# A two-layer graph-attention kernel: the second layer's node update written into a full table of node rows by an adding scatter, instead of gathered later from a compact table

### Which function is being tuned?

```python
h = maximum(layernorm(x), 0)
h = gat_conv(h, W1, al1, ar1, residual=False)   # a node without an incoming edge gets 0
h = gat_conv(h, W2, al2, ar2, residual=True)
x = x + h
#   gat_conv: feat = h @ W; softmax over the edges of each dst of leaky_relu(el[src] + er[dst]);
#             elu(segment_sum(feat[src] * a, dst) (+ h))
h = maximum(layernorm(x), 0)
hid = relu(concat(h[src], h[dst], edge_attr) @ mW1 + mb1)
agg = segment_sum(hid @ mW2 + mb2, src)
x = x + h + relu(concat(h, agg) @ uW1 + ub1) @ uW2 + ub2
```

### What was edited?

A table `Xfull` in DRAM gets one row for every node and, behind those, a spare row for every edge (62,848 rows of 1 KB). During the sort, ScalarE's queue issues eleven DRAM-to-DRAM copies that fill it from `x`. Layer 2 no longer gathers rows of `x` and no longer adds them on VectorE: GpSimd scatters each tile of 128 output rows into `Xfull` with a transfer that adds, an edge that ends its node's run into the node's row, any other edge into its own spare row. The messages gather rows of `Xfull` by node number, without the lookups in `end_of`, the gathers from `x` and the second gathers from `X1`. The update loads its tiles from `Xfull` and gathers nothing from `X1`; its gathers from `GS` stay. Core of the diff:

```diff
...
 PAD_KEY = NODE_TILES * P - 1
 assert PAD_KEY >= N_NODES
 NO_ROW = EDGES
+SPARE_ROW = PAD_KEY + 1
+FULL_ROWS = SPARE_ROW + EDGES
+COPIES = 10
 G = 256
 GT = G // P
 GROUPS = EDGES // G
...
     by_src = dram("by_src", [EDGES + 1, ROW], I32)
     end_of = dram("end_of", [P * NODE_TILES, 1], I32)
     H1 = dram("H1", [EDGES + 1, D], F32)
-    X1 = dram("X1", [EDGES + 1, D], F32)
+    Xfull = dram("Xfull", [FULL_ROWS, D], F32)
     GS = dram("GS", [EDGES, HIDDEN], F32)
 
     with ctx:
...
         ub2r = sb("ub2r", [P, D])
         end_d = sb("end_d", [P, NODE_TILES], I32)
         end_s = sb("end_s", [P, NODE_TILES], I32)
-        ends = sb("ends", [P, TILES, 3], I32)
+        ends = sb("ends", [P, TILES, 2], I32)
+        own_dst = sb("own_dst", [P, TILES], I32)
+        spare = sb("spare", [P, TILES], I32)
+        put = sb("put", [P, TILES], I32)
+        copied = sem("x_copied")
 
         def reached(v, n):
 
...
                     pool.memset(tri[:, :], 1.0)
                     pool.memset(trilow[:, :], 1.0)
                     pool.memset(headsel[:, :, :], 1.0)
+                    pool.iota(spare[:, :], pattern=[[P, TILES]], base=0, channel_multiplier=1)
                     pool.iota(iota_t[:, :], pattern=[[1, NODE_TILES]], base=0, channel_multiplier=0,
                               allow_small_or_imprecise_dtypes=True)
                     pool.drain()
...
                     sp.wait_ge(table_up, 1)
                     sp.dma_start(end_of.rearrange("(p n) o -> p (n o)", p=P), end_d[:, :]).then_inc(table_up, 16)
                     sp.wait_ge(table_up, 17)
-                    sp.wait_ge(z_out, 64)
+                    sp.wait_ge(z_out, 48)
+
+                @block.scalar
+                def _(act):
+                    each = N_NODES // COPIES
+                    for k in range(COPIES):
+                        act.dma_start(Xfull[k * each:(k + 1) * each, :], x[k * each:(k + 1) * each, :]).then_inc(copied, 16)
+                    act.dma_start(Xfull[N_NODES:FULL_ROWS, :], x[0:FULL_ROWS - N_NODES, :]).then_inc(copied, 16)
 
 
 
...
             first_layer = layer == 1
             w = w1 if first_layer else w2
             wal, war = (wa[:, 2 * (layer - 1), :, :], wa[:, 2 * layer - 1, :, :])
-            n_in = 2 if first_layer else 3
+            n_in = 2
 
             SLOTS = UN if first_layer else 2 * UN
             TURN = 6 if first_layer else 3
...
 
                         def store(g, s, i):
                             sp.wait_ge(res_made, g + 1)
-                            sp.dma_start(target[bass.ds(g * G, G), :].rearrange("(j p) d -> p j d", p=P), res[:, s, :, :]).then_inc(stored[s], 16)
+                            sp.dma_start(H1[bass.ds(g * G, G), :].rearrange("(j p) d -> p j d", p=P), res[:, s, :, :]).then_inc(stored[s], 16)
 
                         if first_layer:
                             pipelined(sp, [(load_rows, 0), (load_keys, TURN - 2), (store, TURN + 7)], GROUPS, SLOTS)
-                        else:
-                            pipelined(sp, [(store, TURN + 7)], GROUPS, SLOTS)
-                        for s in range(SLOTS):
-                            sp.wait_ge(stored[s], 16 * len(range(s, GROUPS, SLOTS)))
+                            for s in range(SLOTS):
+                                sp.wait_ge(stored[s], 16 * len(range(s, GROUPS, SLOTS)))
 
                     @block.gpsimd
                     def _(pool):
...
                                 pool.sem_inc(apart, 1)
                             for j in range(GT):
                                 for q in range(n_in):
-                                    source = x if first_layer or q == 2 else H1
+                                    source = x if first_layer else H1
                                     pool.indirect_dma_start(
                                         out=xin[:, s, j, q, :], out_offset=None, in_=source,
                                         in_offset=bass.IndirectOffsetOnAxis(ap=idx[:, s, j, q:q + 1], axis=0)).then_inc(x_in[s], 16)
...
                                             out=found[:, s, j, q:q + 1], out_offset=None, in_=end_of,
                                             in_offset=bass.IndirectOffsetOnAxis(ap=flat[:, s, j, q:q + 1], axis=0)).then_inc(found_in[s], 16)
 
-                        pipelined(pool, [(gathers, 0)], GROUPS, SLOTS)
+                        def scatter(g, s, i):
+                            pool.wait_ge(res_made, g + 1)
+                            pool.sem_inc(apart, 1)
+                            for j in range(GT):
+                                pool.indirect_dma_start(
+                                    out=Xfull, out_offset=bass.IndirectOffsetOnAxis(ap=put_g[:, s, j:j + 1], axis=0),
+                                    in_=res[:, s, j, :], in_offset=None,
+                                    bounds_check=FULL_ROWS - 1, oob_is_err=True, compute_op=ALU.add).then_inc(stored[s], 16)
+
+                        if first_layer:
+                            pipelined(pool, [(gathers, 0)], GROUPS, SLOTS)
+                        else:
+                            pool.wait_ge(copied, 16 * (COPIES + 1))
+                            pool.sem_inc(apart, 1)
+                            pipelined(pool, [(gathers, 0), (scatter, TURN + 7)], GROUPS, SLOTS)
+                            for s in range(SLOTS):
+                                pool.wait_ge(stored[s], 16 * GT * len(range(s, GROUPS, SLOTS)))
 
                     @block.vector
                     def _(dve):
...
                                     dve.wait_ge(found_in[s], 16 * GT * 2 * i)
 
                                 dve.tensor_scalar(idx[:, s, :, 0:2], rows[:, s, :, :], float(N_NODES - 1), None, ALU.min)
+                                dve.tensor_copy(own_dst[:, bass.ds(g * GT, GT)], rows[:, s, :, 1])
                                 dve.tensor_scalar(parts[:, s, :, :, 0], rows[:, s, :, :], 7, None, ALU.arith_shift_right)
                                 dve.tensor_scalar(parts[:, s, :, :, 1], rows[:, s, :, :], P - 1, None, ALU.bitwise_and)
                             else:
-                                dve.tensor_copy(idx[:, s, :, :], ends[:, bass.ds(g * GT, GT), :]).then_inc(idx_made, 1)
+                                dve.tensor_copy(idx[:, s, :, :], ends[:, bass.ds(g * GT, GT), 0:2]).then_inc(idx_made, 1)
 
                         def join_parts(g, s, i):
                             dve.scalar_tensor_tensor(flat[:, s, :, :], parts[:, s, :, :, 1], float(NODE_TILES),
...
 
                             dve.wait_ge(found_in[s], 16 * GT * 2 * (i + 1))
                             dve.tensor_copy(ends[:, bass.ds(g * GT, GT), 0:2], found[:, s, :, :])
-                            dve.tensor_copy(ends[:, bass.ds(g * GT, GT), 2:3], idx[:, s, :, 1:2])
 
                         def stats(g, s, i):
                             dve.wait_ge(x_in[s], 16 * GT * n_in * (i + 1))
...
 
                             dve.wait_ge(exp_made, g + 1)
                             if reached(i, 1):
-                                dve.wait_ge(stored[s], 16 * i)
-                            ins = dve.scalar_tensor_tensor(res[:, s, :, :], exp_r[:, :, :], -1.0, r[:, s % 2, :, :], ALU.add, ALU.max)
-                            if first_layer:
-                                ins.then_inc(res_made, 1)
-
-                        def add_x(g, s, i):
-                            dve.tensor_tensor(res[:, s, :, :], res[:, s, :, :], xin[:, s, :, 2, :], ALU.add).then_inc(res_made, 1)
+                                dve.wait_ge(stored[s], (16 if first_layer else 16 * GT) * i)
+                            if not first_layer:
+                                dve.tensor_copy(put_g[:, s, :], put[:, bass.ds(g * GT, GT)])
+                            dve.scalar_tensor_tensor(res[:, s, :, :], exp_r[:, :, :], -1.0, r[:, s % 2, :, :], ALU.add, ALU.max).then_inc(res_made, 1)
 
                         def drain():
                             dve.drain()
...
                         dve.memset(top[:, :, :], 0.0)
                         dve.memset(den[:, :, :], 0.0)
                         dve.memset(acc[:, :, :, :], 0.0)
+                        if not first_layer:
+
+                            dve.tensor_tensor(at_end[:, :], ends[:, :, 1], spare[:, :], ALU.is_equal)
+                            dve.tensor_scalar(spare[:, :], spare[:, :], float(SPARE_ROW), None, ALU.add)
+                            dve.drain()
+                            dve.tensor_tensor(own_dst[:, :], own_dst[:, :], spare[:, :], ALU.subtract)
+                            dve.drain()
+                            dve.tensor_tensor(own_dst[:, :], own_dst[:, :], at_end[:, :], ALU.mult)
+                            dve.drain()
+                            dve.tensor_tensor(put[:, :], own_dst[:, :], spare[:, :], ALU.add)
                         dve.drain()
 
                         if first_layer:
...
```

(81 more changed lines are left out.)

### What does the profiler show before the change?

How to read it: one execution, slowest core, us unless ns; L and a number is a source line. 1 busy time by engine, 2 the same in 40 slices (tenths; PEclk the granted TensorE clock), 3 DMA queues, 4 the chain that set the end, 5 groups by cost and what they waited for, 6 DMA issues and landing times. The chain is left out here.

```text
span 3667.1 us, 67290 instructions
## 1 busy us (share of the span) xinstructions
PE 3301.0 (90%) x19146; PEld 2548.3 (69%) x19146; DVE 2929.0 (80%) x8585; ACT 1864.9 (51%) x3759; POOL 2571.2 (70%) x2403
## 2 busy tenths in 40 slices
PE   3799658899969999669999997999999999999999
PEld 0355324444435545359999997899999999999998
DVE  7899648888858877747666664889899999898998
ACT  0366448888724434324444443555555555555554
POOL 2266577777448888377777771888787878787875
PEclk8999868888878888779999999999999999999999
DMA  2000012222223433223222232333333333333332
GB/s 61 4 4 4 9 53 76 76 75 76 59 81 112 112 109 112 68 56 88 86 86 81 86 86 67 98 101 101 100 100 100 100 101 104 99 100 100 103 100 75
DMA packets 312116, 293.92 MB, mean 80 GB/s; under 512 B 126182, under 2 KB 262079, under 8 KB 312029
## 3 DMA queue, kind: packets, MB, share of 16 engines
q1 hardware_dynamic: 204381, 162.15, 14.2%
q0 software_dynamic: 107648, 130.77, 13.3%
HBM read 317.09 MB, written 104.86 MB: 115 GB/s over the span
## 5 line engine op out<-in xcount | busy, mean ns | idle before, releaser
L1221 POOL DMA_INDIRECT u_xt<-X,u_idx x391 | 395.1, 1010 | 213.4 <-issue 114.8
L1230 POOL DMA_INDIRECT u_gb<-GS,u_idx x391 | 447.4, 1144 | 119.0 <-issue 108.3
L1341 ACT ACTIVATE u_xn<-u_xt,u_nmr,u_rstd 128x256 f32<-128x256 f32 x391 | 214.1, 594 | 396.7 <-DVE u_nmr L1271 390.2
L563 POOL DMA_INDIRECT g_xin<-in_x,g_idx x300 | 319.1, 1064 | 105.2 <-issue 90.2
L563 POOL DMA_INDIRECT g_xin<-H,g_idx x200 | 248.7, 1244 | 131.6 <-DVE g_idx L590 71.2
L801 PE MATMUL g_F_ps<-g_hT,w 128*128 128x256 f32 x800 | 297.1, 536 | 28.0 <-ACT g_hT L738 27.8
L1289 DVE SCALAR_TENSOR_TENSOR u_uT_lo<-u_uT_ps,u_uT_hi 128x512 fp32r<-128x512 f32 x391 | 251.5, 685 | 72.8 <-ACT u_uT_hi L1347 72.3
L917 POOL DMA_INDIRECT m_found<-end_of,m_flat x200 | 191.0, 955 | 127.3 <-issue 50.6
L1321 ACT ACTIVATE u_gb<-ub1r 128x512 f32<-128x512 f32 x391 | 225.5, 624 | 91.8 <-DVE u_ua L1301 81.3
L1347 ACT ACTIVATE u_uT_hi<-u_uT_ps 128x512 fp32r<-128x512 f32 x391 | 212.8, 596 | 109.8 <-PE u_uT_ps L1379 104.4
L1368 PE MATMUL u_U_ps<-uw_hi,u_hT_lo 128*128 128x512 f32 x782 | 262.5, 417 | 6.5 <-DVE u_hT_lo L1283 6.5
(11 more groups left out here) (213 smaller groups left out, 9038.0 us busy)
## 6 DMA issues: line engine op xcount, KB each, us to landing
u_xt<-in_x SPq DMA_DIRECT2D x195, 256.0 KB
out_dram<-u_ot SPq DMA_DIRECT2D x195, 256.0 KB
GS<-m_gs SPq DMA_DIRECT2D x50, 512.0 KB, 4.1
H<-g_res SPq DMA_DIRECT2D x50, 256.0 KB, 2.2
X<-g_res SPq DMA_DIRECT2D x50, 256.0 KB, 2.1
u_xt<-X,u_idx POOLq DMA_INDIRECT x391
u_gb<-GS,u_idx POOLq DMA_INDIRECT x391
g_xin<-in_x,g_idx POOLq DMA_INDIRECT x300, 2.8
```

The source lines that it names most:

```text
L563: pool.indirect_dma_start(out=xin[:, s, j, q, :], out_offset=None, in_=source, in_offset=bass.IndirectOffsetOnAxis(ap=idx[:, s, j, q:q + 1 ...
L1221: pool.indirect_dma_start(out=xt[:, s, j, :], out_offset=None, in_=X1, in_offset=bass.IndirectOffsetOnAxis(ap=idx[:, s, 0, j:j + 1], axis= ...
L1230: pool.indirect_dma_start(out=gb[:, s, j, :], out_offset=None, in_=GS, in_offset=bass.IndirectOffsetOnAxis(ap=idx[:, s, 1, j:j + 1], axis= ...
L1341: last = act.activation(xn[:, s % 2, j, :], xt[:, s, j, :], ACT.Identity, scale=rstd[:, j:j + 1], bias=nmr[:, j:j + 1])
```

### How long did it take before?

| | before |
|---|---|
| time, median (us) | 3665.72 |
| profiled span (us) | 3667.1 |
| PE / VectorE (DVE) / ScalarE (ACT) / POOL busy (us) | 3301.0 / 2929.0 / 1864.9 / 2571.2 |
| sort, about (us from the start) | 0 to 440 |
| layer 1, about | 440 to 1040 |
| layer 2, about | 1040 to 1510 |
| messages, about | 1540 to 2210 |
| update, about | 2210 to 3667 |
| DMA, 30 to 60 us, the weights' loads (GB/s) | 123 |
| PE busy of the 100 us from 1480 to 1580 (us) | 48.33 |

### What was predicted before the run?

PE was taken to bound the messages and update, GpSimd's queue layer 2. Sum: 3666 - 16 (messages, update) - 10 (layer 2) + 10 (copy) = 3650 us, range 3590 to 3745; within 2% had 0.73.

### Faster or slower?

The kernel now needs 2.4% more time.

The changed kernel takes 3756.18 us (two runs, 3748.73 and 3763.63) against 3665.72 us: the ratio is 1.0243, with a 95% interval from 1.0191 to 1.0296. The profiled span is 3761.9 us against 3667.1 us.

The account below looks back on a forecast made before the run.

Parts of the forecast that it names:

- the copy was priced at 10 us: Copy beside the sort: 64 MB at 123 GB/s takes 523 us; the sort's small scatters land later, mostly hidden; adds 10 us.
- The prediction's counter-case: Sort's second pass some 120 us later, through held ScalarE or queued small writes: 3770 us; slower by over 2% had 0.17.
- 26 were forecast: Gains outside the copy: 16 us in the messages and the update, 10 us in layer 2.
- their term: Start of the messages: first group skips a lookup and second gather, some ten transfers of about 1.2 us; 12 us gained.
- The step from "ends well before layer 2" to "costs little": Copy during the sort: done well ahead of layer 2, beside transfers using 3% of the DMA engines, so only 10 us added.
- Layer 2 was forecast 10 us faster: Layer 2, GpSimd's queue: 0.3 us a group, 15 us in all, less 5 us for landing last scatters and preparing indices.
- The price of the new transfer: Layer 2's scatter: priced at the sort's plain scatter, 964 ns, against 1238 ns for the gather that goes.
- The messages and the update were forecast 16 us faster: Stage starts, where PE idles: 12 us at the first group of messages and 4 us at the start of the update.

### Why was the prediction wrong?

**The main cause.** The forecast was 3650 us, a little faster; the kernel took 3756 us because the copy that fills the full node table delays the weights' loads. Both start at about 23 us. The weights landed at 234 us instead of 43 us, and all engines meet behind the work on them, so the sort's second pass began 127.8 us later (266.9 us instead of 139.1). With nothing but the copy added to the kernel before, the time was 3796.37 us, 129.5 us up, with the second pass 128.9 us later and every later stage within 2 us of what it was.

**The step that failed: the copy was priced at 10 us.** The prediction held that the copy would be done before layer 2 needs it and would meanwhile cost only a later landing of the small writes in the sort's second pass, beside transfers that use 3% of the DMA engines. It was done in time, at about 226 us. But the 3% is the share from 240 to 440 us, behind the weights' loads, and the 123 GB/s taken for the copy's rate is a mean over 30 to 60 us, though the loads had ended at 43 us. What else is on the DMA engines when the copy starts was not asked: from 25 to 45 us the kernel before has them busy 74% of the time with the loads on which the first pass ends, and with the copy they are full (101%, 350 GB/s). The term measured 127.8 us instead of 10. The prediction's counter-case, 120 us later through a held ScalarE or through the small writes, had the size but not the cause: ScalarE issued the copies in 7.2 us, and the second pass took 304.3 us as before.

Leaving out the late start, the rest of the change came to 33 us faster where 26 were forecast. That nearness is luck: layer 2 went the other way, the messages gained more than twice their term, and layer 1 gave 8 us that no term had.

**Why the loads were held so long.** It is not bandwidth shared by bytes. From 60 to 200 us the copy's queue and the queue of the weights' loads each moved 851 packets, the copy 44.82 MB in them and the loads 0.90 MB: a load's packet of about 1 KB went through for each packet of the copy, 52 KB on average. With the copy cut into pieces of at most 4 KB (17,072 packets instead of 1,232), started at the same moment and moving 327 to 341 GB/s, GpSimd's wait for the weights fell from 229.9 to 81.3 us. The Trainium skill, "DMA: Bandwidth & Descriptors", section "Queues, rings and completion order", says that each DMA engine serves its queues in turn and changes over only at packet boundaries; the trace agrees, with 851 packets of the one queue against 851 of the other.

**Moving the copy does not make it free.** Issued only after the weights had landed, it left the kernel at 3678.13 us, 1.0034 times the kernel before. The small writes then paid: the store that ends the first pass landed about 28 us late, and the second pass took 331.1 us instead of 304.4, with scatters landing after as much as 51.1 us instead of 3.9. Cut into pieces of at most 4 KB, the copy left the second pass at 304.6 us, but ScalarE was held for 160 us issuing it and the pass started at 183.3 us: 3675.49 us. The step from "ends well before layer 2" to "costs little" failed by three different routes.

**Layer 2 was forecast 10 us faster and became 12.1 us slower** (505.0 to 517.1 us; 521 us in the two kernels with the copy moved or cut). That GpSimd's queue sets it, with six transfers a group before and after, held: in 400 us of the changed layer its transfers and the gaps before them make 402 us, only 16 of them a wait for VectorE. The price of the new transfer was mis-sized: the 964 ns of a plain scatter in the sort, of rows of two words, was used for one that adds rows of 1 KB. The adding scatter took 1552 ns at least and 1865 ns on average, where the gather that went had 1238. With a plain scatter in its place (1416 ns on average, 982 at least) layer 2 took 480.5 us, so the adding costs 517.1 - 480.5 = 36.6 us there, and with a scatter that does not add the layer would have gained 24.5 us (505.0 - 480.5).

**The messages and the update were forecast 16 us faster and became 36.9 us faster.** The reason held: PE is full in both stages (578.16 of 580 us and 1381.27 of 1400 us), and nearly all of the gain is in the starts. The first result of the messages comes 63.0 us after their first load instead of 85.3, and the update's first output 28.6 us after the last of the messages instead of 37.1; that is 30.8 of the 36.9 us. The forecast counted the transfers that left; in the code the second gathers also stood one pipeline step behind the first, and that step went with them. How much of the 30.8 us is that step was not tried.

**What stays open.** Layer 1 became 8 us shorter in every kernel with the change (588.7 to 590.7 us, against 597.2 and 598.8 without it), copy or no copy early. The time of GpSimd's 200 lookups in `end_of` goes with it: they take 195.4 to 196.6 us there against 203.3 and 204.9, with the same idle time before them. Which small edit shortens them was not tried. Nor was it shown why a plain scatter takes 1416 ns in layer 2 and 964 in the sort. The rest of the update took 1352.4 us in the changed kernel and 1339 us in the two kernels with the copy moved or cut, at the same code; executions of one kernel differ by as much (3748.73 and 3763.63 us for the changed kernel, 3669.81 to 3686.40 for the one with small pieces), so nothing is read from it. Small pieces issued by an engine that has nothing to do meanwhile were not tried either, so it is not shown that the change can be made to pay.

### What carries over to other kernels?

Before a bulk copy is put into an "idle" stage, list the transfers that are in flight in its own time and the wait that each one ends; a stage's mean DMA share shows neither. Here a copy in packets of 52 KB made small transfers beside it wait, loads and stores alike, since the queues moved packet for packet. Smaller pieces spared them but held the engine that issued them, so that engine should have nothing to do meanwhile. Price an adding scatter from an adding scatter of the same rows. Work taken off a queue that the busy engine does not wait for was worth time here mainly at the start of a stage.

### What did the hardware show that was not expected?

A store on SyncE's queue that landed in 2.1 us took 29.8 us beside the copy's large packets, and the issue of a weight matrix, 0.40 to 1.09 us in the kernel before, held SyncE for up to 106.18 us. ScalarE handed over 1,232 packets of a copy in 7.2 us and needed 160 us for 17,072. The late weights cost a second time: GpSimd's splitting of them, which used to run beside the counting, ran beside VectorE's eight multiplications, whose median went from 418 to 2108 ns. The counting without GpSimd beside it ended 20 us sooner (at about 102 instead of 121 us): in the kernel before, beside the splitting from 43 to 65 us, one of its 128x128 comparisons took 2055 ns on average, against 245 from 25 to 42 us.
